# Attention with a routed feed-forward: stage 1 unrolled, norm 2 written straight into the scatter rows

**Profile.** How to read it: one execution, slowest core, us unless ns; L and a number is a source line. 1 busy time by engine, 2 the same in 40 slices (tenths; PEclk the granted TensorE clock), 3 DMA queues, 4 the chain that set the end, 5 groups by cost and what they waited for, 6 DMA issues and landing times.

```text
span 292.5 us, 7077 instructions
## 1 busy us (share of the span) xinstructions
PE 222.0 (76%) x1797; PEld 209.9 (72%) x1798; DVE 192.4 (66%) x673; ACT 129.9 (44%) x336; POOL 179.7 (61%) x262
## 2 busy tenths in 40 slices
PE   5688997868367343699988779999999999996000
PEld 4467886757256233599988779999999999996000
DVE  3267886889445359257746468777777778996280
ACT  2588896855041120034433234444444445474120
POOL 6223432320777777777777778888887566677530
PEclk9999999998865755789999999999999999999655
DMA  5365986769899521353321134222223554112681
GB/s 173 110 171 122 262 190 206 229 193 203 189 200 304 168 68 47 85 148 97 94 76 55 57 102 113 84 83 82 82 82 94 180 148 124 34 37 87 198 268 36
DMA packets 50138, 38.61 MB, mean 132 GB/s; under 512 B 4849, under 2 KB 44851, under 8 KB 50112
## 3 DMA queue, kind: packets, MB, share of 16 engines
q1 hardware_dynamic: 31216, 20.25, 26.2%
q10 hardware_dynamic: 14576, 9.52, 13.7%
q0 software_dynamic: 4320, 8.53, 8.9%
HBM read 20.74 MB, written 15.89 MB: 125 GB/s over the span
## 4 chain that ended last, share of the span: by engine, by line
PE 42%; DVE 15%; POOL 14%; DMA 11%; issue 7%; ACT 3%; ACTq 3%; SPq 2%; DVEq 1%; POOLq 0%
PE bank L1080 18%; PE bank L1064 18%; POOL slots L398 9%; DMA gs<-gauss_d 3%; DVE xs L893 3%; DMA eout<-ys,dst 2%; PE bank L1052 2%; POOL eout L432 2%; DMA rows<-xm 2%; DVE st L653 2%; POOL rs L373 2%; DVE xm L664 2%; ACTq L485 1%; DMA yb<-eout 1%; DVE al L708 1%
## 5 line engine op out<-in xcount | busy, mean ns | idle before, releaser
L432 POOL DMA_INDIRECT eout<-ys,dst x71 | 72.2, 1017 | 22.8 <-issue 16.3
L398 POOL DMA_INDIRECT slots<-rows,slot x64 | 62.9, 982 | 30.8 <-issue 29.9
L1080 PE MATMUL bank<-wo,hid 128*128 x568 | 75.4, 276 | 5.1 <-DVE ys L868 5.1
L1064 PE MATMUL bank<-xT,wi_t 128*128 128x128 f32 x568 | 75.2, 275 | 0.2 <-DVE wi_t L860 0.2
L1080 PEld LDWEIGHTS bank<-wo,hid 128*128 128x128 f32 x568 | 68.9, 192 | 6.4 <-issue 6.3
L1064 PEld LDWEIGHTS bank<-xT,wi_t 128*128 128x128 f32 x568 | 69.3, 192 | 0.5 <-issue 0.4
L875 DVE TENSOR_TENSOR pre<-bank,binT 128x512 f32<-128x512 f32 x71 | 49.0, 690 | 28.4 <-PE bank L1064 27.8
L605 ACT ACTIVATE hid<-pre 128x512 f32<-128x512 f32 x71 | 44.8, 631 | 48.8 <-DVE pre L875 45.7
L594 ACT ACTIVATE xT<-bank 128x128 f32<-128x128 f32 x71 | 19.4, 274 | 41.8 <-PE bank L1052 41.7
L860 DVE COPY wi_t<-wi 128x512 f32 x71 | 31.0, 437 | 1.1 <-issue 0.9
L887 DVE TENSOR_SCALAR dst<-xin,eidf 128x1 uint32<-128x1 f32 x71 | 19.0, 268 | 12.5 <-DMA eout<-ys,dst 12.5
(11 more groups left out here) (141 smaller groups left out, 306.8 us busy)
## 6 DMA issues: line engine op xcount, KB each, us to landing
xin<-slots SPq DMA_DIRECT2D x71, 66.0 KB, 1.9
yb<-eout SPq DMA_DIRECT2D x8, 512.0 KB, 5.2
xs<-in_x SPq DMA_DIRECT2D x8, 256.0 KB, 4.7
enc<-in_ctx SPq DMA_DIRECT2D x8, 256.0 KB, 3.4
gs<-gauss_d SPq DMA_DIRECT2D x8, 256.0 KB, 4.6
rows<-xm SPq DMA_DIRECT2D x8, 256.0 KB, 5.1
wi<-in_w_in ACTq DMA_DIRECT2D x4, 512.0 KB, 5.2
wo<-in_w_out ACTq DMA_DIRECT2D x4, 512.0 KB, 9.3
```

Of the source, the lines that this page charges most:

```text
L398: g.indirect_dma_start(slots, bass.IndirectOffsetOnAxis(ap=slot[:, j, n:n + 1], axis=0), rows[:, n, :], None).then_inc(s_scat[h], 16)
L432: g.indirect_dma_start(eout, bass.IndirectOffsetOnAxis(ap=dst[a][:, :], axis=0), ys[a][:, :], None, bounds_check=NROWS - 1, oob_is_err=Fal ...
L1064: ins = mm(p_H[a % 2][:, c * P:(c + 1) * P], wi_t[a % 3][:, c * P:(c + 1) * P], xT[a % 2][:, :], start=True, stop=True)
L1080: ins = mm(p_Y[a % 2][:, 0:P], hid[a % 3][:, c, :], wo[:, bass.ds(ev * M + c * P, P)], start=c == 0, stop=c == MC - 1)
```

**Old kernel.**

| | before |
|---|---|
| median of 3 runs | 294.57 us (293.01 to 295.48) |
| span of the profiled execution | 292.5 us (no time of its own was recorded for it) |
| PE busy | 222.0 us (76%) |
| DVE busy | 192.4 us (66%) |
| POOL busy | 179.7 us (61%) |
| ACT busy | 129.9 us (44%) |
| chain that ended last | PE 42%, DVE 15%, POOL 14%, DMA 11%, issue 7% |

**Reference program.**

```python
# x, ctx (32, 128, 128) float32; every batch has a window centre condB_pt and a length _lenS2
h = layernorm(x)
score = einsum('nqh,hk,nlk->nql', h, W_a, ctx)           # masked to |l - pt| <= 16 and l <= len
align = softmax(score) * exp(-(l - pt)**2 / 128)
x = x + tanh(concat(align @ ctx, h) @ W_c.T)
h = layernorm(x)                                         # "norm 2"
top_w, top_idx = top_k(h @ W_gate, 2); top_w = softmax(top_w)   # 8 experts
x = x + sum over the 2 chosen experts e of top_w * (gelu(h @ W_in[e] + b_in[e]) @ W_out[e] + b_out[e])
```

**Patch.** Stage 1 has no loops any more. DVE adds EPS to the variance itself (`ve`) and forms `nb1`, so that POOL keeps one power for each norm and group. Norm 2 is written into `rows` by DVE, and the copies by DMA and their waits on the SP queue are gone. The idle writes (`apart`) on DVE are gone. On POOL the order around the first scatters is now: power of group 5, 4 scatters, power of group 6, 6 scatters, power of group 7, 22 scatters. Before, `step(k, r, first)` ran `first` ahead of the power: 4 scatters, power 5, 6 scatters, power 6, 6 scatters, power 7, 16 scatters.

The parts of the diff below stand in this order: SyncE, GpSimd, VectorE, TensorE, and last the loop that is unrolled on VectorE, TensorE and ScalarE alike.

```diff
             def step(k, r):
...
-                kk, a, ok = live(k, r, -2, NG, 2)
-                if ok:
-                    copy_rows(kk, a)
-
-            step(1, 0)
-            with sp.Fori(1, 2) as k:
-                step(k, 1)
-                step(k + 1, 0)
-            for st in range(5, NG + 2):
+
+            for st in range(2, NG):
                 step(st // 2, st % 2)
...
-            rstd1(0, 0)
-            rstd1(0, 1)
-            step(0, 0)
-            step(0, 1)
-            with pool.Fori(1, 3) as k:
-                step(k, 0)
-                step(k, 1)
-
-            def first_rows():
-
-                pool.wait_ge(s_fill[0], 16 * FILLS)
-                pool.wait_ge(s_slot, 1)
-                pool.wait_ge(s_rows, 16 * HG)
-                scatter(0, 0, 2)
-
-            step(3, 0, first_rows)
-            step(3, 1, lambda: scatter(0, 2, 5))
-            step(4, 0, lambda: scatter(0, 5, 8))
-            scatter(0, 8, HB)
+            def rstd1(g):
+                pool.wait_ge(q["ve1"], g + 1)
+                g_pow(rs1[:, g % 2], ve1[:, g % 2]).then_inc(q["rs1"], 1)
+
+            def rstd2(g):
+                pool.wait_ge(q["ve2"], g + 1)
+                g_pow(rs2[:, g % 2], ve2[:, g % 2]).then_inc(q["rs2"], 1)
+
+            rstd1(0)
+            rstd1(1)
+            for st in range(6):
+                rstd1(st + 2)
+                if st:
+                    rstd2(st - 1)
+            rstd2(5)
+            pool.wait_ge(s_fill[0], 16 * FILLS)
+            pool.wait_ge(s_slot, 1)
+            pool.wait_ge(q["xm"], HG)
+            scatter(0, 0, 2)
+            rstd2(6)
+            scatter(0, 2, 5)
+            rstd2(7)
+            scatter(0, 5, HB)
             pool.wait_ge(s_fill[1], 16 * FILLS)
             pool.wait_ge(s_slot, 2)
-            pool.wait_ge(s_rows, 16 * NG)
+            pool.wait_ge(q["xm"], NG)
...
                 ins.then_inc(s_st, 1)
                 dve.wait_ge(s_st, n)
-                apart(nc.vector, 2 if st is st1 else 3)
                 for b in range(GB):
                     ins = v.bn_aggr(mv[:, a, b, :], st[:, a, b, :])
                 ins.then_inc(s_mv, 1)
+                dve.wait_ge(s_mv, n)
+                v.tensor_scalar(ve[:, a], mv[:, a, :, 1], EPS, None, ALU.add).then_inc(s_ve, 1)
...
+            def shift1(g, a):
+
+                dve.wait_ge(q["rs1"], g + 1)
+                v.scalar_tensor_tensor(nb1[:, a], mv1[:, a, :, 0], -1.0, rs1[:, a], ALU.mult, ALU.mult).then_inc(q["nb1"], 1)
...
-                    if isinstance(g2, int):
-                        wait(dve, s_rows, 16 * (g2 - 1))
-                    normalise(lambda b: xm[:, a2, b, :], xsrc(g2), mv2, rs2, a2, q["rs2"], q["xm"], g2 + 1)
+                    normalise(lambda b: rows[:, GB * g2 + b, 0:P], xsrc(g2), mv2, rs2, a2, q["rs2"], q["xm"], g2 + 1)
...
                     ins.then_inc(q["al"], 1)
+                if okn:
+                    shift1(gn, an)
...
-                    transpose4(p_xmT, xm[:, a2], q["Txm"])
+                    transpose4(p_xmT, rows[:, GB * g2:GB * (g2 + 1)], q["Txm"])
...
-            with dve.Fori(1, 3) as k:
+            for k in range(1, 3):
```

More of the change, by code:

```diff
@@ L78, in build @@
         neg = sb("neg", [P, 512])
-        mhalf, epsc, mone = sb("mhalf", [P, GB]), sb("epsc", [P, GB]), sb("mone", [P, GB])
+        mhalf = sb("mhalf", [P, GB])
         revidx = sb("revidx", [P, E])
@@ L103, in build @@
         st1, mv1 = sb("st1", [P, 2, GB, 6]), sb("mv1", [P, 2, GB, 2])
-        ve1, rs1 = sb("ve1", [P, 2, GB]), sb("rs1", [P, 2, GB])
-        mr1, nb1 = sb("mr1", [P, 2, GB]), sb("nb1", [P, 2, GB])
+        ve1, rs1, nb1 = (sb(n, [P, 2, GB]) for n in ("ve1", "rs1", "nb1"))
         st2, mv2 = sb("st2", [P, 2, GB, 6]), sb("mv2", [P, 2, GB, 2])
@@ L114, in build @@
         logits = sb("logits", [P, NB, E])
-        idle_v, idle_p, idle_a = sb("idle_v", [1, 4]), sb("idle_p", [1, 1]), sb("idle_a", [1, 1])
+        idle_p, idle_a = sb("idle_p", [1, 1]), sb("idle_a", [1, 1])
         r1, r2, r3 = (sb(n, [P, HB, E]) for n in ("r1", "r2", "r3"))
@@ L163, in build @@
         s_bT, s_bTc = sem("s_bT"), sem("s_bTc")
-        names = ("st1 mv1 ve1 rs1 mr1 nb1 xn st2 mv2 ve2 rs2 xm Tenc encc Txn xnc G Gc V Vc S msk nmx exp rinv al "
+        names = ("st1 mv1 ve1 rs1 nb1 xn st2 mv2 ve2 rs2 xm Tenc encc Txn xnc G Gc V Vc S msk nmx exp rinv al "
                  "Tal alc O tanh x1 Txm xmc gate logc").split()
@@ L172, in build @@
         t_down, t_y, t_dst = (sem("t_" + n) for n in "down y dst".split())
-        s_idle, s_rows = sem("s_idle"), sem("s_rows")
+        s_idle = sem("s_idle")
         s_f1, s_ft, s_sum, s_f2 = sem("s_f1"), sem("s_ft"), sem("s_sum"), sem("s_f2")
@@ L184, in wait, with apart @@
                 eng.wait_ge(s, value)
[L186 to L192, removed]
+        def apart():
+            nc.gpsimd.tensor_tensor(idle_p[:, :], mhalf[0:1, 0:1], mhalf[0:1, 0:1], ALU.add).then_inc(s_idle, 1)
         def live(k, r, d, n, u):
@@ L240, in load_window @@
                              ).then_inc(s_winb[a], 16)
[L242 to L247, removed]
             load_x(0, 0)
@@ L345, in _ @@
             g.memset(mhalf[:, :], -0.5).then_inc(s_cst, 1)
-            g.memset(epsc[:, :], EPS).then_inc(s_cst, 1)
-            g.memset(mone[:, :], -1.0).then_inc(s_cst, 1)
             g.memset(ident[:, :], 0.0).then_inc(s_id, 1)
@@ L366, in _, with g_pow @@
             g.memset(rows[:, :, SECOND + 1:ROW], 0.0).then_inc(s_cst, 1)
[L368 to L393, removed]
+            def g_pow(rs, ve):
+                return g.tensor_tensor(rs, ve, mhalf[:, :], ALU.pow)
             def scatter(h, n0, n1):
@@ L430, in store_y @@
                     pool.wait_ge(s_idle, t - t0 + 1)
-                    apart(nc.gpsimd)
+                    apart()
                 g.indirect_dma_start(eout, bass.IndirectOffsetOnAxis(ap=dst[a][:, :], axis=0), ys[a][:, :], None,
@@ L569, in _ @@
             fill(0, 1)
-            with act.Fori(1, 3) as k:
+            for k in range(1, 3):
                 step(k, 0)
@@ L648, in window, with stats @@
                 v.tensor_tensor(mask[:, :], above[:, :], below[:, :], ALU.max).then_inc(s_g, 1)
-            def stats(src, st, mv, a, s_st, s_mv, n):
+            def stats(src, st, mv, ve, a, s_st, s_mv, s_ve, n):
                 for b in range(GB):
@@ L672, in stats1 @@
                 dve.wait_ge(s_x[a], 16 * (kk + 1))
-                stats(xsrc(g), st1, mv1, a, q["st1"], q["mv1"], g + 1)
+                stats(xsrc(g), st1, mv1, ve1, a, q["st1"], q["mv1"], q["ve1"], g + 1)
+            def shift1(g, a):
+                dve.wait_ge(q["rs1"], g + 1)
+                v.scalar_tensor_tensor(nb1[:, a], mv1[:, a, :, 0], -1.0, rs1[:, a], ALU.mult, ALU.mult).then_inc(q["nb1"], 1)
             def step(k, r, more=lambda i: None):
@@ L679, in step @@
                 k2, a2, ok2 = live(k, r, -2, NG, 2)
-                kf, af, okf = live(k, r, 1, NG, 2)
                 kn, an, okn = live(k, r, 2, NG, 2)
-                g0, g1, g2, gf = 2 * k0 + a0, 2 * k1 + a1, 2 * k2 + a2, 2 * kf + af
+                g0, g1, g2, gn = 2 * k0 + a0, 2 * k1 + a1, 2 * k2 + a2, 2 * kn + an
                 if ok0:
@@ L685, in step @@
                     dve.wait_ge(s_winb[a0], 32 * (k0 + 1))
-                    apart(nc.vector, 1)
                     sv = p_S[:, :].rearrange("p (b l) -> p b l", b=GB)
@@ L717, in step @@
                     dve.wait_ge(q["x1"], g1 + 1)
-                    apart(nc.vector, 0)
-                    stats(xsrc(g1), st2, mv2, a1, q["st2"], q["mv2"], g1 + 1)
+                    stats(xsrc(g1), st2, mv2, ve2, a1, q["st2"], q["mv2"], q["ve2"], g1 + 1)
                 more(6)
@@ L723, in _ @@
             window()
+            shift1(0, 0)
             stats1(0, 1)
+            shift1(1, 1)
             step(0, 0)
             step(0, 1)
-            with dve.Fori(1, 3) as k:
+            for k in range(1, 3):
                 step(k, 0)
@@ L756, in route @@
                     dve.wait_ge(q["logc"], HG * (h + 1))
-                    dve.wait_ge(s_cst, 12)
+                    dve.wait_ge(s_cst, 10)
                 linked()
@@ L940, in transpose4 @@
                 for b in range(GB):
-                    ins = tr(dst_p[:, b * P:(b + 1) * P], src[:, b, :], ident[:, :])
+                    ins = tr(dst_p[:, b * P:(b + 1) * P], src[:, b, 0:P], ident[:, :])
                 ins.then_inc(s, 1)
@@ L1036, in _ @@
             pe.wait_ge(s_bTc, 1)
-            with pe.Fori(1, 3) as k:
+            for k in range(1, 3):
                 step(k, 0)
```

**Forecast.** Bound: stage 1 on VectorE, then POOL's scatters one after another, whose waits run to the last scatter and then TensorE. Sum: 7.6 - 3.7 - 1.5 + 1.6 = +4.0 us, so 298.6 us, range 293.5 to 303.

**After the run.** Change in run time: +2.5%.

| | before | after |
|---|---|---|
| median time | 295.02 us (293.01 to 296.79, 4 runs) | 302.91 us (301.33 to 303.74, 4 runs) |
| ratio | 1 | 1.0246 (95% interval 1.019 to 1.0302) |
| span of the profiled execution | 292.5 us | 300.3 us (its own time 302.24 us) |
| PE busy | 222.0 us | 225.6 us |
| DVE busy | 192.4 us | 197.0 us |

What follows compares the result with a forecast made beforehand.

Steps and rivals of the forecast that it cites:

- six scatters behind the power of group 6: On POOL: six of the first ten scatters move behind that power, adding 6 x 1.26 = 7.6 us to the chain.
- the gains ahead of that power: In stage 1, ahead of power 6: 3.7 us and 1.5 us won, less 1.6 us of added VectorE work.
- 3.7 us of window waits: Masks of groups 4 and 5: without row copies window loads go earlier, saving waits of 3.22 and 0.51 us.
- 1.5 us of other gains: Stage 1: loops' turns and fewer transfers beside ScalarE's stall may give 1.5 us, as an estimate.
- 1.6 us for VectorE: Stage 1: three small operations more a group, three idle writes fewer, costing 0.4 us net, 1.6 us over four groups.
- ScalarE's stand in its own DMA issues: ScalarE stands 7.54 us in its DMA issues until 81.84, ahead of group 6's tanh, so power 6 can't come much earlier.
- The strongest other way: ScalarE's 7.54 us stall goes, power 6 comes 7.5 us earlier, kernel ends near 292.5 us; no separate chance given.

**Why the prediction was wrong.**

**The main cause, and forecast as such: six scatters behind the power of group 6.** The change lets POOL take the power of group 6 after four scatters; before, it took it after ten. The forecast was that the power can't come earlier, so that six scatters of 1.26 us, 7.6 us, are added behind it. That was right. With only this order put into the kernel before, it took 304.01 us beside 296.30; with only this order taken out of the changed kernel, it took 294.98 beside the same 296.30 (the changed kernel itself: 302.91). From the start of the power of group 6 to the last scatter passed 80.5 to 80.8 us in the four kernels with ten scatters ahead of it, and 88.3 to 88.5 us in the three with four: 7.8 us, the 7.6 us and some 0.2 us on top.

That power 6 is meant, and not power 5, which also went ahead of its scatters, two runs show: with power 6 alone put back the kernel took 295.75 us, with power 5 alone put back 303.02 us. The Trainium skill says in "Perfetto Trace Analysis", section "Per-engine timelines", that GpSimd is strictly first in, first out; the trace agrees: POOL stood 6.54 us before that power, with 28 scatters of the half behind it in its program.

**The step that failed: the gains ahead of that power, 3.7 us of window waits and 1.5 us of other gains, less 1.6 us for VectorE.** The prediction took these as won in full, 3.6 us net, and so came to +4.0 us where +7.9 us was measured. The runs show about a third of them. With the order on POOL undone, the rest of the change took 0.9954 of the time of before (0.9902 to 1.0006), some 1.3 us less, at best 2.9 and perhaps nothing. With the order changed in both kernels, the rest took 302.91 us in place of 304.01, and the power of group 6 came at 88.68 us in place of 89.99, 1.31 us earlier. That last pair, one profile of each kernel, shows what became of each term.

The 3.7 us of waits came for the greater part. VectorE masks the scores of a group when the loads of its window have landed. The masks of groups 4 and 5 waited 3.22 and 0.51 us in the profile of before, and 2.41 and 1.05 us in the run with only the order changed, 3.46 in all. The copies on the sync queue had held up the window loads, as forecast. Without them both masks wait 0.21 us for TensorE's scores: 3.04 us won. The prediction counted the waits to their end, and not to what releases next; that is 0.42 us of the miss.

The 1.6 us for VectorE was about right. Without its wait, a step from mask to mask took 6.87 to 6.89 us in both kernels with the copies and takes 7.38 and 7.37 us after the change, 0.49 us more a group where 0.4 had been forecast. So the two steps became 2.05 us shorter, and not 3.04. The three steps ahead of them became 0.36 us longer in all.

The 1.5 us for the loops' turns and for ScalarE's stand in its own DMA issues did not come. It was an estimate that no row priced, and it is the largest part of the miss. From the mask of group 5 to the power of group 6, ScalarE's stand included, only 0.14 us was won. The stand fell from 7.54 to 6.63 us between the two profiles, but it took 6.78 us with the copies in place, and up to 7.14 us in other runs without them. So this fall is no gain of the change that could be shown.

The last part lies outside the sum. In this pair the first mask came 0.52 us later after the change, because the first scores began at 14.38 and not at 13.85 us. In the profiles of kernels with the same code up to there they began between 13.11 and 14.38 us, so this is taken as chance. The account closes: 0.52 + 0.36 - 2.05 - 0.14 = -1.31 us.

The profile of before hides most of this gain. There the power came at 88.96 us, only 0.28 us later than after the change, because that execution had got ahead early. TensorE's eight score matmuls of group 0 took 1.16 us in it. They took 2.08 us, with a start within 0.01 us, in the run that changed only the order and so has the same instructions up to there, and 2.07 or 2.08 us in all other profiles. The Trainium skill says in "TensorE: Matmul & The Clock Gate", Part 1, that the number of slow matmuls at the start varies from run to run; the trace agrees, with 1.16 and 2.08 us for the same eight. The granted clock in the traces can't show it here. From 14 to 19 us it reads 0.50, the 1.2 GHz level, in four of the six profiles with slow matmuls, but 1.00, the 2.4 GHz level, in the other two, the run with only the order changed among them, and 1.00 in that of before as well. TensorE's idle times ahead of it do not tell them apart either: about 2 us before 8.2 us and 0.7 to 0.8 us twice after, in a profile with 0.50 and in that of before alike.

Of the 3.9 us between +4.0 and +7.9, the gains that did not come are 2.3. Most of the rest lies in the kernel before itself: its median was 295.02 us beside the changed kernel and 296.30 and 296.44 us later, and against these 302.91 is 6.6 and 6.5 us longer.

**The strongest other way**, that ScalarE's stand goes away with the copies' traffic and power 6 comes 7.5 us earlier: it did not happen, 6.63 of 7.54 us stayed.

The range, 293.5 to 303, held 302.91 only just. It had been laid around a sum in which a term that could be counted, scatters behind a known instruction, was weighed against an estimate that no row priced as if they were equally sure.

**What to carry to other kernels.**

Where an engine runs short, time-critical work (a power) between long queues of other work (scatters), find when the critical one can be ready at the earliest, and fill the program ahead of it with as much of the other work as fits; work that is done by then is free, each piece behind it is paid. A wait is worth what is left until the next thing it would wait for, here 3.3 of 3.7 us between the two profiles, and work that moves onto the waiting engine comes off again, here 1.0 us. Before a few microseconds of one profile are counted as a gain, look whether the same instructions take the same time in another profile: ScalarE's stand of 7.54 us took 6.78 in the next one.

**What the runs showed of the hardware that had not been expected.**

- The start of the kernel is not the same in each execution: eight matmuls at 13.84 us took 1.16 us once, and 2.08 us in a run with the same instructions up to there. It moved the first mask by 0.92 us (15.05 and 15.97), the second by 2.11 us (20.66 and 22.77) and the power of group 6 by 1.03 us (88.96 and 89.99). The granted clock of the stretch from 14 to 19 us reads 1.00 in both traces.
- A 256 KB copy between two buffers of the core's own memory held the sync queue for 7.37 us, from its issue to the next one, where the copy of the kernel before, in the other direction, held it for 5.78 us; at the next copy it was 7.35 and 5.22 us. Why was not tried.
